# Output projection, norm and gate moved from the routing stage into the last attention units

## The chip, the cores and the metric

The kernel runs on one core of a Trainium2 chip. The metric is the device time of one execution in microseconds (us), of which three were taken for the kernel before; their median is the number to compare. Beside them one execution was profiled.

## What is computed

2048 tokens of 256 features. First a graph layer (a dense 2048 x 2048 adjacency, a row sum and a self product) and a residual; then a layer norm gives `xn2`, and this block, in the reference's words cut to what matters here:

```python
q, k, v = x @ Wq + bq, x @ Wk + bk, x @ Wv + bv      # 8 heads of 32
attn = softmax(q @ k.T / sqrt(32))
o = (attn @ v) @ Wo + bo
h = layernorm(x + o) * ln1_g + ln1_b
probs = softmax(h @ gate_W + gate_b)                 # 8 experts
idx, gw = argmax(probs), max(probs)
out = (gelu(h @ W1[idx] + b1[idx]) @ W2[idx] + b2[idx]) * gw
```

The value bias `bv` isn't added to v; since the softmax rows sum to one, `bv @ Wo + bo` is added as one row after the output projection.

## The kernel before

The program is four stages, each a block of five engine programs with a barrier between blocks: the graph layer with the projections, attention (`phase_attend`, from line 468), routing (`phase_route`, from line 814) and experts (`phase_experts`, from line 1125). Engines run their own lists in order; semaphores join them.

**Attention.** 32 units (`UNITS`), unit u being head u // 4 and row group u % 4 of 512 rows. In unit u PE takes 16 score tiles of unit u (line 683, three PSUM banks `ps_e`) and, between them, 16 products for the maxima of unit u + 2 (line 623, banks `ps_m`), which VectorE reduces (line 747). ScalarE takes the exponentials (line 729) into a ring of three groups of four tiles; PE multiplies each group with v (`values`, line 640, bank `ps_o`), POOL adds pairs of its tiles (line 600), and PE sums the pairs (line 653, `ps_d`). The last group's values stand at j == 1 of the next unit, the second half of the sums at j == 5, the addition over column tiles at j == 8 (line 662), after which VectorE divides (lines 770 and 774) and SP stores the unit's output to memory in four pieces (line 559). In the last two units there are no maxima left to take. Beside all this, each unit takes one 128 x 1024 piece of expert weights apart into two halves of half precision: SP loads it into `stage` (line 545), POOL scales it (line 592), ScalarE rounds it (line 720), POOL subtracts (line 608). SP's list is one queue: per unit the scores' completion, then query and key loads, the row of maxima, the stores of the unit before and the next weight piece. The weights of the routing stage are loaded by `load_route_weights` (line 801) after the first row of maxima.

**Routing.** SP loads for each of the four row groups the attention outputs (`ot_b`, line 881) and the rows of xn2 (`xr_all`, line 883), then the experts' second bias (line 885). PE makes the bias row in two products (line 1052), VectorE adds `bo` (line 934), and POOL adds the result to each group's rows (line 908). Then per tile of 128 rows: PE projects (line 1061, two banks), VectorE adds (line 945) and takes statistics (line 938); per group VectorE joins them (lines 954 and 956), POOL raises the variance to -1/2 (line 900), VectorE centres and scales (lines 960 and 967), SP stores the rows (line 888), PE transposes each tile (line 1070), ScalarE copies it (line 1117) and PE multiplies by the gate (line 1077). Groups 0 and 1 are projected first, groups 2 and 3 each behind the gates of an earlier one. POOL makes the constants (lines 912 to 925) behind the last additions. When all 16 gates are done VectorE adds the gate bias (line 985, the logits) and goes through a chain of small steps: the expert and gate weight of each token (the latter stored as a column of `hx`, line 891), counts, places, the inverted list (`from_row`, `to_row`, line 1034) and the packed list of experts (`packed_e`, line 1045).

**Experts.** 23 slots of 128 tokens. POOL gathers the rows of `hx` of the first five slots (line 1181), and SP copies the slot's two W1 halves inside SBUF (line 1171) with two buffers; PE transposes the tokens (line 1207), multiplies up (line 1212) and down (line 1218); later slots are gathered when an earlier one is through.

## Time and profile before

| | |
|---|---|
| median of 3 runs | 855.88 us (852.6 to 856.15) |
| profiled execution | 857.44 us, span on the core 855.7 us |
| mean granted clock of PE | 0.934 |
| busy share of the span | PE 86%, PEld 41%, DVE 68%, ACT 53%, POOL 62% |
| attention, first score to last value product | 142.6 to 626.2 us |
| an ordinary unit, 575.5 to 590.7 us | 15.2 us: PE 14.30, DVE 11.83, ACT 10.19, POOL 12.44 busy |
| routing block | 634.9 to 701.1 us |
| experts | from 701.4 us to the end |

The span is the time from the first to the last instruction in the profile; the execution's own time has some 2 us around it. A busy PE is not a PE at its peak, since products overlap. PE, DVE (VectorE), ACT (ScalarE), POOL (GpSimd) and SP (SyncE) are the engines, PEld the weight loads of PE; a name with q behind it is an engine's own sequencer.

### The profile page before, as it was taken

What the parts mean: (1) busy time and instruction counts of PE and PEld (TensorE: products, weight loads), DVE (VectorE), ACT (ScalarE), POOL (GpSimd) and SP (SyncE); (2) the same over time, 40 slices, a digit from 0 to 9 for tenths busy, and PEclk for the clock granted to TensorE, in tenths of its full rate; (3) what the DMA queues carried; (4) which work ended last, traced back from release to release, by engine and by line L of the source; (5) the groups of instructions that cost most, each with busy time, mean ns of one, the idle gap of its engine ahead of it and who ended that gap; (6) DMA issues with size and microseconds to landing.
All of it is one profiled execution on the core that took longest, in us unless ns stands there. A gap on an engine that the chain in (4) does not pass through costs nothing. (4 is left out here: it accounts for less than half of the span.)

```text
span 855.7 us, 14801 instructions
## 1 busy us (share of the span) xinstructions
PE 732.0 (86%) x5083; PEld 352.7 (41%) x5083; DVE 579.9 (68%) x1175; ACT 454.0 (53%) x935; POOL 528.5 (62%) x380
## 2 busy tenths in 40 slices
PE   3599859999999999999999999999857836999996
PEld 1377622222222222222222222222125726999885
DVE  5889428877777777777877778777105753656553
ACT  1568511766676676766766666666720104444431
POOL 2268741788787887878878788887935210333332
PEclk9699975999999999999999999999977758999999
DMA  9877341121211212111121111211025226676660
GB/s 331 319 253 240 115 139 38 52 63 33 84 34 41 76 34 76 41 54 63 35 64 52 56 43 54 63 34 56 28 85 189 65 46 242 238 263 253 233 247 15
DMA packets 64697, 95.09 MB, mean 111 GB/s; under 512 B 11884, under 2 KB 51760, under 8 KB 62448
## 3 DMA queue, kind: packets, MB, share of 16 engines
q1 hardware_dynamic: 61680, 86.00, 29.8%
q0 software_dynamic: 2944, 8.14, 3.2%
q8 instruction: 42, 0.69, 0.3%
q14 instruction: 31, 0.25, 0.1%
HBM read 55.24 MB, written 15.61 MB: 83 GB/s over the span
## 5 line engine op out<-in xcount | busy, mean ns | idle before, releaser
L747 DVE TENSOR_REDUCE max_part<-ps_m 128x1 f32<-128x512 f32 x512 | 322.1, 682 | 82.1 <-PE ps_m L623 80.0
L729 ACT ACTIVATE p_ring<-ps_e 128x512 f32<-128x512 f32 x512 | 275.9, 607 | 184.9 <-PE ps_e L683 184.8
L600 POOL TENSOR_TENSOR pair_sum<-p_ring 128x1024 f32<-128x1024 f32 x128 | 298.8, 2355 | 102.5 <-PE ps_d L653 82.9
L623 PE MATMUL ps_m<-k_st,q_st 96*128 96x512 f16 x512 | 202.8, 398 | 25.5 <-DVE max_part L747 17.1
L683 PE MATMUL ps_e<-q_st,k_st 98*128 98x512 f16 x512 | 194.9, 386 | 1.3 <-ACT p_ring L729 1.3
L640 PE MATMUL ps_o<-p_ring,v_all 128*32 128x512 f32 x1024 | 136.8, 607 | 6.5 <-ACT p_ring L729 2.1
L683 PEld LDWEIGHTS ps_e<-q_st,k_st 98*128 98x128 f16 x512 | 49.5, 98 | 165.0 <-ACT p_ring L729 70.2
L623 PEld LDWEIGHTS ps_m<-k_st,q_st 96*128 96x128 f16 x512 | 50.5, 99 | 95.9 <-DVE max_part L747 56.8
L1274 ACT ACTIVATE hid<-ps_h,b_b 128x128 f32<-128x128 f32 x184 | 52.5, 370 | 70.3 <-DVE b_b L1292 49.9
L1187 POOL DMA_INDIRECT out<-out_b,to_row x23 | 25.4, 1105 | 93.2 <-DVE out_b L1316 91.6
L653 PE MATMUL ps_d<-pair_sum,ones_b 128*32 128x512 f32 x512 | 66.7, 592 | 2.3 <-POOL pair_sum L600 2.3
L1212 PE MATMUL ps_h<-th,w1h_b 128*128 128x128 f16 x368 | 51.2, 221 | 6.3 <-DVE tl L1286 4.2
L1212 PE MATMUL ps_h<-tl,w1h_b 128*128 128x128 f16 x368 | 51.2, 221 | 0.0
L1212 PE MATMUL ps_h<-th,w1l_b 128*128 128x128 f16 x368 | 51.2, 221 | 0.0
L1218 PE MATMUL ps_y<-w2h,hid_h 128*128 x184 | 50.2, 273 | 0.0
L1218 PE MATMUL ps_y<-w2h,hid_l 128*128 x184 | 50.2, 273 | 0.0
L1218 PE MATMUL ps_y<-w2l,hid_h 128*128 x184 | 50.2, 273 | 0.0
L770 DVE RECIPROCAL inv<-ps_d 128x128 f32<-128x128 f32 x32 | 29.9, 935 | 22.9 <-PE ps_d L662 22.9
L640 PEld LDWEIGHTS ps_o<-p_ring,v_all 128*32 128x32 f32 x1024 | 20.2, 108 | 52.6 <-ACT p_ring L729 39.8
L1301 DVE TENSOR_SCALAR hid_h<-hid 128x512 f16<-128x512 f32 x46 | 19.5, 424 | 31.6 <-ACT hid L1274 29.2
L286 DVE CUSTOM_DVE_ANT_0 junk_v<-adj_b,xn 128x2048 f32<-128x2048 int32 x16 | 36.6, 2287 | 5.0 <-issue 4.4
L1181 POOL DMA_INDIRECT tok<-hx_scratch,from_row x23 | 22.6, 981 | 28.0 <-POOLq L816 21.3
(186 smaller groups left out, 985.9 us busy)
## 6 DMA issues: line engine op xcount, KB each, us to landing
adj_b<-in_adj SPq DMA_DIRECT2D x16, 1024.0 KB, 8.0
stage<-in_W SPq DMA_DIRECT2D x32, 512.0 KB, 3.9
w1h_b<-w1h SPq DMA_DIRECT2D x23, 512.0 KB
w1l_b<-w1l SPq DMA_DIRECT2D x23, 512.0 KB
k_st<-kh_scratch SPq DMA_DIRECT2D x24, 128.0 KB, 2.5
q_st<-qh_scratch SPq DMA_DIRECT2D x96, 32.0 KB, 2.0
x_all<-in_x SPq DMA_DIRECT2D x4, 512.0 KB, 5.6
kh_scratch<-qk SPq DMA_DIRECT2D x32, 64.0 KB, 2.5
```

Source lines behind the costliest of these rows:

```text
L286: nc.vector.tensor_tensor_reduce(out=junk_v[:, :], in0=adj_b[:, t % RING, :], in1=xn0[:, :], scale=1.0, scalar=0.0, op0=ALU.mult, op1=ALU.add,
L600: nc.gpsimd.tensor_tensor(pair_sum[:, g % 2, :, :], tiles[:, 0:2, :], tiles[:, 2:4, :], ALU.add).then_inc(pairs_added, 1)
L623: nc.tensor.matmul(ps_m[n % BANKS][:, :], q_st[0:QW, c, (j // NG) * P:(j // NG + 1) * P], k_st[0:QW, head % 2, (j % NG) * GW:(j % NG + 1) ...
L640: m = nc.tensor.matmul(ps_o[i * HD:(i + 1) * HD, :], v_all[:, KG * g + i, u // NG, :], p_ring[:, n % RING, i, :], start=g == 0, stop=g == ...
L653: m = nc.tensor.matmul(ps_d[i * HD:(i + 1) * HD, :], ones[:, :], pair_sum[:, i // 2, i % 2, :], start=half == 0, stop=half == 1, skip_grou ...
L683: nc.tensor.matmul(ps_e[n % BANKS][:, :], k_st[0:QM, head % 2, j * P:(j + 1) * P], q_st[0:QM, c, :], start=True, stop=True).then_inc(score ...
L729: nc.scalar.activation(p_ring[:, n % RING, j % KG, :], ps_e[(NT * u + j) % BANKS][:, :], ACT.Exp, scale=SCALE / MS).then_inc(probs_ready, 1)
L747: nc.vector.tensor_reduce(max_part[:, j:j + 1], ps_m[n % BANKS][:, :], AX.X, ALU.max).then_inc(piece_max, 1)
L770: nc.vector.reciprocal(inv[:, :], ps_s[:, P:2 * P]).then_inc(inv_ready, 1)
L1212: return nc.tensor.matmul(ps_h[f // HALF][:, (f % HALF) * P:(f % HALF + 1) * P], w1_b[w][:, s % 2, kc, f * P:(f + 1) * P], x[:, s % 2, kc ...
L1218: return nc.tensor.matmul(ps_y[s % 2][:, 0:D], hid16[x][:, s % KEPT, f * P:(f + 1) * P], T[w][:, bass.ds(e, 1), f, :].rearrange("p a d -> ...
L1274: last = nc.scalar.activation(hid[:, f, :], ps_h[half][:, (f % HALF) * P:(f % HALF + 1) * P], ACT.Gelu_apprx_tanh, bias=b1_b[:, s % 2, f:f ...
```

## The change

- The projection, the residual sum, the norm, the store of the rows, the transposes and the gates of all four groups stand in the attention block now, with the logits as its last step. Group 0's projection is in unit 30 and group 1's in unit 31, at j = 2, 3, 6 and 7; the turns and gates of group 0 are in unit 31; groups 2 and 3 come behind the last unit.
- SP loads the rows of xn2 and the outputs in the same queue, group by group, from unit 29 on. The rows lie in `stage`, in an unused key buffer and in a free slot of the ring; the outputs lie in the v columns of heads 0 to 3.
- The bias row is made once, in unit 0 at j = 3, and added by PE as a third product of each tile (a row of ones times the bias row). POOL's additions go.
- The weight pieces run two units ahead, so that the last two units have none.
- The constants of the routing stage and b2's load begin with the routing block; the first VectorE steps no longer wait for them.
- `from_row` is made before `to_row`, the eight steps of `slot_w` after it, and POOL issues the first five gathers in the routing block, behind the landing of the gate column.

```diff
+        LATE = UNITS - 2
+        W_AHEAD = 2
+        bv_col, wo, gate_w, rows, gate_b, w_in = (T[n] for n in ("bv_col", "wo", "gate_w", "rows", "gate_b", "w_in"))
+        logits = T["logits"]
+        ht_b = sb("ht_b", [P, 2, KC, P])
+        stats, mv = sb("stats_c", [P, GT, 6]), sb("mv_c", [P, NT, 2])
+        var, rstd = sb("var_c", [P, NT]), sb("rstd_c", [P, NT])
+        last_ring = p_ring[:, (GROUPS * UNITS - 3) % RING, :, :].rearrange("p a q -> p (a q)")
+        rows_of = [buf.rearrange("p (t d) -> p t d", d=D) for buf in
+                   (stage[:, :], k_st[:, 0, :].bitcast(F32), last_ring[:, 0:GT * D], last_ring[:, GT * D:2 * GT * D])]
+        BOTH = 2 * GT
+        ps_wo, ps_ht = ([bank[n][:, 0:D] for bank in (ps_m, ps_e)] for n in range(2))
+        ps_gate = ps_m[2][:, 0:NT * E]
+        ones_row = sb("ones_row", [1, P])
...
+        def late_bank(banks, t):
+
+            return banks[t % 2 if t >= BOTH else 0]
+
+        def o_piece(g, kc, i):
+
+            return v_all[:, g % 2 * KC * GT + kc * GT + i, 0:D // 2 // HD, :].rearrange("p h d -> p (h d)")
...
+            def load_rows(g):
+                if g == 0:
+                    sp.wait_ge(w_split, 4 * E)
+                elif g >= 2:
+                    sp.wait_ge(values_done, GROUPS * UNITS - 2)
+                    sp.wait_ge(pairs_added, GROUPS * UNITS - 2)
+                sp.dma_start(rows_of[g], dr["xn2"][g * GW:(g + 1) * GW, :].rearrange("(t p) d -> p t d", p=P)).then_inc(xr_in[g], 16)
+
+            def load_output(g):
+                sp.wait_ge(values_done, GROUPS * (UNITS - NG))
+                sp.wait_ge(o_stored, 16 * GT * (UNITS - NG + g + 1))
+                if g >= 2:
+                    sp.wait_ge(wo_done, GT * (g - 1))
+                for kc in range(KC):
+                    first = g % 2 * KC * GT + kc * GT
+                    sp.dma_start(v_all[:, first:first + GT, 0:D // 2 // HD, :].rearrange("p t h d -> p t (h d)"),
+                                 dr["ot"][g, :, kc * P:(kc + 1) * P, :].rearrange("t p q -> p t q")).then_inc(ot_in[g], 16)
+
+            def store_h(g):
+                sp.wait_ge(h_ready, GT * (g + 1))
+                sp.dma_start(dr["hx"][g * GW:(g + 1) * GW, 0:D].rearrange("(t p) d -> p t d", p=P),
+                             rows_of[g]).then_inc(h_stored, 16)
+
             load_k(0)
             for u in range(3):
                 load_q(u)
             load_weights(0)
             store_row(0)
+            load_weights(1)
             load_route_weights(sp, T, dr)
+            load_weights(2)
             for u in range(UNITS):
                 if u:
                     sp.wait_ge(scores_done, NT * u)
@@ -574,18 +628,32 @@
                     load_k(u // NG + 1)
                 if u + 1 < UNITS:
                     store_row(u + 1)
+                if u == UNITS - 1:
+                    store_h(0)
+                    load_rows(2)
+                    load_rows(3)
                 if u:
                     store_output(u - 1)
-                if u + 1 < UNITS:
-                    load_weights(u + 1)
+                if u + 1 + W_AHEAD < UNITS:
+                    load_weights(u + 1 + W_AHEAD)
+                if u == LATE - 1:
+                    load_rows(1)
+                    load_rows(0)
+                if u >= LATE - 1:
+                    load_output(u - LATE + 1)
             store_output(UNITS - 1)
+            load_output(NG - 1)
+            for g in range(1, NG):
+                store_h(g)
+            sp.wait_ge(h_stored, 16 * NG)
...
+            def weights_lo(b):
+                hi, lo = halves(b)
+                pool.wait_ge(w_hi, b + 1)
+                nc.gpsimd.tensor_tensor(lo, stage[:, :], hi, ALU.subtract).then_inc(w_split, 1)
+
+            def rstd_of(g):
+                q = slice(g * GT, (g + 1) * GT)
+                pool.wait_ge(var_ready, g + 1)
+                nc.gpsimd.tensor_tensor(rstd[:, q], var[:, q], T["minus_half"][:, 0:GT], ALU.pow).then_inc(rstd_ready, 1)
+
+            for b in range(W_AHEAD):
+                scale_weights(b)
+                weights_lo(b)
+            scale_weights(W_AHEAD)
             for u in range(UNITS):
                 add_pairs(u, 0)
                 add_pairs(u, 1)
-                hi, lo = halves(u)
-                pool.wait_ge(w_hi, u + 1)
-                nc.gpsimd.tensor_tensor(lo, stage[:, :], hi, ALU.subtract).then_inc(w_split, 1)
+                if u + W_AHEAD < UNITS:
+                    weights_lo(u + W_AHEAD)
+                if u == LATE:
+                    rstd_of(0)
                 add_pairs(u, 2)
+                if u == UNITS - 1:
+                    rstd_of(1)
                 add_pairs(u, 3)
-                if u + 1 < UNITS:
-                    scale_weights(u + 1)
+                if u + 1 + W_AHEAD < UNITS:
+                    scale_weights(u + 1 + W_AHEAD)
+            rstd_of(2)
+            rstd_of(3)
...
+                if n == 0:
+                    pe.wait_ge(bias_ready, 1)
...
+            def bias():
+                pe.wait_ge(w_in, 16 * N_ROUTE)
+                pe.wait_ge(bv_ready, 1)
+                for kc in range(KC):
+                    m = nc.tensor.matmul(ps_o[:, 0:D], ht_b[:, 0, kc, :], wo[:, kc, :], start=kc == 0, stop=kc == KC - 1)
+                m.then_inc(bias_done, 1)
+
+            def project(t):
+                g, i = t // GT, t % GT
+                pe.wait_ge(ot_in[g], 16 * KC)
+                if t == 0:
+                    pe.wait_ge(piece_max, NT * UNITS)
+                if t:
+                    pe.wait_ge(y_ready, t - 1 if t > BOTH else t)
+                bank = late_bank(ps_wo, t)
+                for kc in range(KC):
+                    nc.tensor.matmul(bank, o_piece(g, kc, i), wo[:, kc, :], start=kc == 0, stop=False)
+                nc.tensor.matmul(bank, ones_row[:, :], rows["bo"][0:1, :], start=False, stop=True).then_inc(wo_done, 1)
+
+            def turn_row(t):
+                pe.wait_ge(h_ready, t + 1)
+                if t:
+                    pe.wait_ge(ht_ready, t - 1 if t > BOTH else t)
+                for kc in range(KC):
+                    m = nc.tensor.transpose(late_bank(ps_ht, t)[:, kc * P:(kc + 1) * P], rows_of[t // GT][:, t % GT, kc * P:(kc + 1) * P],
+                                            ident[:, :])
+                m.then_inc(h_turned, 1)
+
+            def gate(t):
+                pe.wait_ge(ht_ready, t + 1)
+                for kc in range(KC):
+                    m = nc.tensor.matmul(ps_gate[:, t * E:(t + 1) * E], ht_b[:, t % 2, kc, :], gate_w[:, kc, :],
+                                         start=kc == 0, stop=kc == KC - 1)
+                m.then_inc(gate_done, 1)
+
+            def turn_and_gate(t):
+                turn_row(t)
+                if t:
+                    gate(t - 1)
...
+                    if u == 0 and j == 3:
+                        bias()
+                    if u >= LATE and j in (2, 3, 6, 7):
+                        project(GT * (u - LATE) + (2, 3, 6, 7).index(j))
+                    if u == UNITS - 1 and j in (10, 11, 14, 15):
+                        turn_and_gate((10, 11, 14, 15).index(j))
             values(UNITS - 1, GROUPS - 1)
+            for t in range(2 * GT, 3 * GT):
+                project(t)
             sums(UNITS - 1, 1)
             over_column_tiles(UNITS - 1)
+            for t in range(GT, 2 * GT):
+                turn_and_gate(t)
+            for t in range(3 * GT, NT):
+                project(t)
+            for t in range(2 * GT, NT):
+                turn_and_gate(t)
+            gate(NT - 1)
...
+            def keep_turned(t):
+                act.wait_ge(h_turned, t + 1)
+                if t >= 2:
+                    act.wait_ge(gate_done, t - 1)
+                else:
+                    act.wait_ge(bias_done, 1)
+                nc.scalar.activation(ht_b[:, t % 2, :, :].rearrange("p a b -> p (a b)"), late_bank(ps_ht, t),
+                                     ACT.Copy).then_inc(ht_ready, 1)
+
+            for b in range(W_AHEAD):
+                weights_hi(b)
             for u in range(UNITS):
                 for j in range(NT):
                     n = GROUPS * u + j // KG
@@ -732,10 +886,15 @@
                         copy_values(u - 1)
                     if j == 6 and u:
                         copy_sums(u - 1)
-                    if j == 7:
-                        weights_hi(u)
+                    if j == 7 and u + W_AHEAD < UNITS:
+                        weights_hi(u + W_AHEAD)
+                    if u == UNITS - 1 and j in (11, 12, 15):
+                        keep_turned((11, 12, 15).index(j))
             copy_values(UNITS - 1)
+            keep_turned(3)
             copy_sums(UNITS - 1)
+            for t in range(GT, NT):
+                keep_turned(t)
...
+            def make_bias():
+                dve.wait_ge(bias_done, 1)
+                nc.vector.tensor_tensor(rows["bo"][:, :], ps_o[:, 0:D], rows["bo"][:, :], ALU.add).then_inc(bias_ready, 1)
...
+            def sum_rows(g):
+
+                dve.wait_ge(xr_in[g], 16)
+                for t in range(g * GT, (g + 1) * GT):
+                    dve.wait_ge(wo_done, t + 1)
+                    nc.vector.tensor_tensor(rows_of[g][:, t % GT, :], late_bank(ps_wo, t), rows_of[g][:, t % GT, :],
+                                            ALU.add).then_inc(y_ready, 1)
+                    if t > g * GT:
+                        statistics(t - 1)
+                statistics((g + 1) * GT - 1)
...
+                if u >= LATE:
+                    sum_rows(u - LATE)
                 for j in range(NT):
+                    if u == 0 and j == 0:
+                        spread_bv()
+                    if u == 0 and j == 4:
+                        make_bias()
                     if u + 2 < UNITS:
                         reduce_piece(u + 2, j)
                     if j == 7 and u + 1 < UNITS:
@@ -791,7 +999,19 @@
                         normalise(u - 1)
                 if u + 2 < UNITS:
                     join_maxima(u + 2)
+                if u >= LATE:
+                    centre(u - LATE)
+                    scale_shift(u - LATE)
+            sum_rows(2)
             normalise(UNITS - 1)
+            centre(2)
+            scale_shift(2)
+            sum_rows(3)
+            centre(3)
+            scale_shift(3)
+            dve.wait_ge(gate_done, NT)
+            nc.vector.tensor_tensor(logits[:, :, :], ps_gate.rearrange("p (t e) -> p t e", e=E),
+                                    gate_b[:, :].unsqueeze(1).to_broadcast([P, NT, E]), ALU.add).then_inc(row_mv, 1)
...
+            pool.wait_ge(h_stored, 16 * (NG + 1))
+            pool.wait_ge(rows_known, 1)
+            for s in range(AHEAD):
+                pool.indirect_dma_start(T["tok"][:, s, :], None, dr["hx"],
+                                        bass.IndirectOffsetOnAxis(ap=T["from_row"][:, s:s + 1], axis=0)).then_inc(
+                                            T["tok_in"][s], 16)
...
+            dve.wait_ge(consts, N_CONST)
             link(nc.vector.tensor_tensor(eq[:, :, :], eq[:, :, :], ids, ALU.mult))
...
+            nc.vector.tensor_scalar(T["from_row"][:, :], ps_i[:, 0:SLOTS], 1.0, -1.0, ALU.max, ALU.add).then_inc(rows_known, 1)
             link(nc.vector.tensor_scalar(spare[:, :], ps_i[:, 0:SLOTS], 0.0, FAR, ALU.is_equal, ALU.mult))
             nc.vector.scalar_tensor_tensor(T["to_row"][:, :], ps_i[:, 0:SLOTS], -1.0, spare[:, :], ALU.add,
                                            ALU.add).then_inc(chain, 1)
             link.n += 1
-            link(nc.vector.tensor_scalar(T["from_row"][:, :], ps_i[:, 0:SLOTS], 1.0, -1.0, ALU.max, ALU.add))
-
+            link(nc.vector.tensor_scalar(slot_w[:, 0, :], iota["pack"][:, :], 0.0, 1.0, ALU.mult, ALU.add))
+            for n in range(1, PACK):
+                link(nc.vector.tensor_scalar(slot_w[:, 0, n:], slot_w[:, 0, n:], float(E), None, ALU.mult))
...
-            pool.wait_ge(T["h_stored"], 16 * (NG + 1))
-
             def gather(s):
-                if s >= AHEAD:
-                    pool.wait_ge(out_ready, s - AHEAD + 1)
+                pool.wait_ge(out_ready, s - AHEAD + 1)
...
-            for s in range(AHEAD):
-                gather(s)
```

## Rows read from the trace of the kernel before

**Rows 1.** The page, 40 slices, PE and its clock; then windows (us; PE, PEld, DVE, ACT, POOL busy, clock).

```profile
PE   3599859999999999999999999999857836999996
...
PEclk9699975999999999999999999999977758999999
...
605.50:618.30 12.80, 10.41 (x68) 2.39 (x71) 1.71 (x4) 9.34 (x19) 11.61 (x7) 1.00 0.15 46
678.00:681.50 3.50, 2.88 (x24) 2.61 (x24) 3.46 (x14) 1.53 (x4) 1.18 (x1) 0.97 0.37 127
```

**Rows 2.** Timeline of PE, units 30 and 31: start us, us, operation, idle before.

```profile
599.02 0.82 PE L683 MATMUL ps_e<-q_st,k_st 98*128 98x512 f16 x3
...
604.78 0.64 PE L662 MATMUL ps_d<-od_raw,add_up 128*32 128x256 f32 x8
...
625.10 1.07 PE L640 MATMUL ps_o<-p_ring,v_all 128*32 128x512 f32 x8 [0.96 <-ACT p_ring L729]
628.49 1.06 PE L653 MATMUL ps_d<-pair_sum,ones_b 128*32 128x512 f32 x8 [2.32 <-POOL pair_sum L600]
```

**Rows 3.** Timeline of DVE: before unit 0, and the routing stage.

```profile
144.19 1.92 DVE L747 TENSOR_REDUCE max_part<-ps_m 128x1 f32<-128x512 f32 x3
...
681.27 1.67 DVE L967 SCALAR_TENSOR_TENSOR v_all<-v_all,rstd_c,row_ln_b 128x256 f32<-128x256 f32 x4
...
687.62 0.29 DVE L985 TENSOR_TENSOR logits<-ps_gate,gate_b_t 128x128 f32<-128x128 f32 x1 [2.93 <-PE ps_gate L1077]
...
700.91 0.17 DVE L1045 CAST packed_e<-slot_f 128x3 int32<-128x3 f32 x1
```

**Rows 4.** The chain that ended last: the first expert product.

```profile
709.38 2.73 PE ps_h L1212 x24
```

**Rows 5.** Timeline of SP's queue: start us, us of issuing, transfer.

```profile
139.37 0.57 SPq L811 DMA_DIRECT2D b_rows_t<-in_b  x1
...
593.65 1.71 SPq L559 DMA_DIRECT2D ot_scratch<-o_unit_t  x4
...
632.81 1.69 SPq L559 DMA_DIRECT2D ot_scratch<-o_unit_t  x4
...
690.66 0.36 SPq L891 DMA_DIRECT2D hx_scratch<-gw  x1
702.59 0.57 SPq L1171 DMA_DIRECT2D w1h_b<-w1h  x1
```

**Rows 6.** DMA issues, 590 to 720 us: count, KB each, us from issue to landing.

```profile
ot_b<-ot_scratch SPq DMA_DIRECT2D x8, 256.0 KB, 3.4
xr_all<-xn_scratch SPq DMA_DIRECT2D x4, 512.0 KB, 5.9
hx_scratch<-v_all SPq DMA_DIRECT2D x4, 512.0 KB, 4.6
...
stage<-in_W SPq DMA_DIRECT2D x2, 512.0 KB, 3.9
b_bc<-in_b SPq DMA_DIRECT2D x1, 1024.0 KB, 8.7
ot_scratch<-o_unit_t SPq DMA_DIRECT2D x16, 16.0 KB, 1.5
...
hx_scratch<-gw SPq DMA_DIRECT2D x1, 8.0 KB, 8.7
```

**Rows 7.** Timeline of PE, the output projection.

```profile
651.33 1.99 PE L1061 MATMUL ps_wo<-wo_t,ot_b 128*128 128x256 f32 x8 [1.91 <-DVE v_all L945]
...
671.19 5.33 PE L1061 MATMUL ps_wo<-wo_t,ot_b 128*128 128x256 f32 x16
```

**Rows 8.** Timeline of POOL, the constants; then the five gathers grouped.

```profile
669.87 0.20 POOL L912 MEMSET ones_c<- 128x128 f16 x1
...
672.45 0.19 POOL L925 CAST iota_f_pack<-iota_i_pack 128x8 f32<-128x8 int32 x1
...
L1181 POOL DMA_INDIRECT tok<-hx_scratch,from_row x5 | 5.0, 1003 | 22.5 <-POOLq L816 21.3 <-issue 1.2
```

More of the change, by code:

```diff
@@ L39 @@
 PR = 8
+AHEAD = 5
 KG = P // HD
@@ new lines, in centre @@
+            def centre(g):
+                q = slice(g * GT, (g + 1) * GT)
+                for t in range(g * GT, (g + 1) * GT):
+                    dve.wait_ge(row_stats, t + 1)
+                    nc.vector.bn_aggr(mv[:, t, :], stats[:, t % GT, :]).then_inc(row_mv, 1)
+                dve.wait_ge(row_mv, GT * (g + 1))
+                nc.vector.tensor_scalar(var[:, q], mv[:, q, 1], EPS, None, ALU.add).then_inc(var_ready, 1)
+                for t in range(g * GT, (g + 1) * GT):
+                    row = rows_of[g][:, t % GT, :]
+                    nc.vector.scalar_tensor_tensor(row, row, mv[:, t, 0:1], rows["ln_g"][:, :],
+                                                   ALU.subtract, ALU.mult).then_inc(centred, 1)
@@ L776, in _, with scale_shift @@
+            def scale_shift(g):
+                dve.wait_ge(rstd_ready, g + 1)
+                for t in range(g * GT, (g + 1) * GT):
+                    dve.wait_ge(centred, t + 1)
+                    row = rows_of[g][:, t % GT, :]
+                    nc.vector.scalar_tensor_tensor(row, row, rstd[:, t:t + 1], rows["ln_b"][:, :],
+                                                   ALU.mult, ALU.add).then_inc(h_ready, 1)
             nc.vector.tensor_reduce(add_up[:, :], ident[:, :].rearrange("p (g d) -> p d g", d=HD), AX.X,
@@ L1001, in _ @@
             nc.vector.reciprocal(gw[:, :], den[:, :]).then_inc(gw_ready, 1)
+            link(nc.vector.tensor_scalar(row_mid[:, :], iota["row"][:, :], -MID, None, ALU.add))
             dve.wait_ge(counted, 1)
@@ L1148, in phase_experts @@
         ps_y, ps_h = [ps("ps_y0"), ps("ps_y1")], [ps("ps_h0"), ps("ps_h1")]
[L1149 removed]
+        scattered = [sem("scattered0"), sem("scattered1")]
         w1_in = [sem("w1_in0"), sem("w1_in1")]
@@ L1357, in phase_rest @@
                 T["b2_bc"] = inner.enter_context(nc.sbuf_tensor("b2_bc", [P, E, D], F32))
+                T["tok"] = inner.enter_context(nc.sbuf_tensor("tok", [P, AHEAD, ROW], F32))
+                T["tok_in"] = [inner.enter_context(nc.semaphore(f"tok_in{n}")) for n in range(AHEAD)]
                 phase_route(nc, T, dr)
```

171 lines of the change are left out of this document (21 added, 150 removed).

## The prediction

> **What bounds the kernel now.** I began with the page's 40 slices: attention is one long stretch at a full clock, then come some five slices in which every engine is half idle, then the experts. In attention the PE line stands at 9 throughout [rows 1], so PE sets the pace of an ordinary unit. The window of one of the last two units, which have no maxima to take, shows PE at 10.4 of 12.8 us and VectorE at 1.7, while POOL (11.6), with its weight halving, is nearly the bound [rows 1]. So there is a little free PE and much free VectorE in two units. The timelines then give the cost of the stretch behind them: the last value product ends at 626.2 [rows 2], the logits at 687.9 [rows 3], 61.7 us in which groups pass one behind the other through PE, VectorE, POOL and back. From the logits to the first expert product it is another 21.5 us [rows 3, 4], a chain of small VectorE steps, then gathers and weight loads. A change of these two stretches is worth what it takes off the chain; anything put into units 30 and 31 is paid by PE.
>
> Four terms make the sum, each an interval of before against the same interval after.
>
> **1. Start of attention.** The route weights must now be in before unit 0, since the bias row is made there. Before, the last of the eight was issued at 139.37 [rows 5]; with 3.9 us, the landing of a stage load [rows 6], it is in by about 143.3, and VectorE comes to the place at 144.19 [rows 3]. Now a 512 KB stage load goes ahead of them: 0.4 us of issue and at most the transfer's part of its 3.9 us, so VectorE waits 0.3 to 2 us, and PE about 1 us, since it has three score banks. The bias product is four records: 0.23 us each at the full clock, 1.99 us for eight [rows 7], twice that at the half clock that PE has there (the 5 in the seventh slice of the PEclk line [rows 1]), so 1.8. The two first weight pieces cost nothing: POOL and ScalarE are idle while VectorE takes 32 maxima. If that cover were short, the first exponentials would wait. Term: **+2.7** (0.9 to 4).
>
> **2. From the third score of unit 30 to the last value product.** Before 27.15 us, 599.02 to 626.17 [rows 2]. PE's own work in it, by the same rows with the overlapping tails off, is 30 scores at 0.22, 8 value products and 4 sums at 1.0, two additions over column tiles at 0.6: 19.9 (with a turn of maxima), the rest is waiting for exponentials. Added are 8 projection tiles of six records (two products and the bias row), 48 at 0.23, 11.0 us; then four transposes and three gates, 22 records of which 24 kept PE busy 2.9 us at nearly full clock [rows 1], 2.6. Together 33.5, and PE is the bound. Waits that I add:
> - The projection of group 0 stands at the third score. The output of unit 28 is stored from 593.65, 1.7 us of issue and 1.5 to land, 596.9 [rows 5, 6]. Two row loads of 512 KB are ahead of the output load in SP's queue. Alone an output load lands in 3.4 us, a row load in 5.9 [rows 6]; nearest here is the second, for it lies behind a megabyte. It lands near 602.3, PE wants it at 599.2: 3.0 us (0.6 to 4). Behind the waiting product stand all scores, so ScalarE and POOL starve too.
> - The same for group 1 at unit 31: normalising of unit 29, store, wait, load, against 8 scores and 3 products: 1.8 (0 to 3).
> - Groups 0 and 1 have one bank, so every second tile waits for VectorE's sum, 0.35 four times, 1.4. The transposes wait twice for ScalarE's copy, which stands behind exponentials: 2.2. Scores 12 to 15 still go at ScalarE's pace: 1.2. Together 9.6.
> Sum 43.1 (33.5 and 9.6 of waits), so **+16.0** (+11 to +20). A bound of my own choosing is the bias row, a product over one partition that no row shows: zero to 3.7 us for its 16 records of the 48. I take the full price, that of the other records with 256 columns. The Trainium skill, "TensorE: Matmul & The Clock Gate", section LDWEIGHTS, says that a weight load takes the time of its columns whatever the contraction; by it the 3.7 stand, and with a free bias row the sum would be 3.7 lower.
> The weight halving leaves units 30 and 31, but POOL is no longer last there, so I count nothing. POOL waits for the variance ahead of rstd, with a pair sum queued behind it; that sum is wanted half a unit later.
>
> **3. From the last value product to the logits.** Before 61.7. After, in order: 0.3 waiting for group 2's output; its four tiles 5.5, which now stand ahead of the sums of unit 31; sums to first store issue 4.3, 628.49 to 632.81 [rows 2, 5]; store 2.8; load 3.8 [rows 5, 6]; four tiles for group 3, 24 records where before 16 took 5.33 us, half of it at the half clock [rows 7]: 7.3; from the last record, 676.5, to the logits, 687.9, 11.4, less 1.7 for the rescaling of the group before, which is now done while group 3 is fetched [rows 3, 7]: 9.7. That is 33.7. The norms of groups 0 to 2 and twelve gates lie beside it. The store of the last group runs from 682.9 (as before), lands 4.6 us later, 687.5 [rows 3, 6], and so hides behind the gates; the new block end costs 0.6 (bounds 0.3 and the 1.5 from 701.1 to the first weight issue [rows 3, 5]). 34.3: **-27.4** (-31 to -22).
>
> **4. From the logits to the first expert product.** Before 21.5. Three pieces now differ.
> - The constants. POOL made them beside the norms, 18 operations from 669.87 to 672.6 [rows 8]; now they begin with the block, 2.8 us, and VectorE wants them after 0.9: +1.9.
> - The gathers. They need the gate column in memory. It was issued 2.75 us after the logits and lands 8.7 later [rows 5, 6], at 699.4; nobody felt it, since the block ended at 701.1 [rows 3]. Now the first gather waits for it: 2.75 + 1.9 + 8.7 = 13.35 behind the logits, 0.9 more to begin, five gathers 6.2, 5.0 busy and 1.2 between them [rows 8]: 20.45. POOL must issue all five before the block can end, so this, and not VectorE's chain (13.2, plus 1.9, plus the eight slot weights), ends the stage.
> - The weights. Their issue stands 1.5 us behind the block's end, 701.08 to 702.59, and the first product came 6.8 later, tokens included [rows 3, 4, 5]. The tokens are now there, so the weights alone decide. No row shows them alone: 3.9 us for one 512 KB load and 0.5 for the second, 4.4, is the floor (the row load of the same size took 5.9 [rows 6]), 6.8 the ceiling. I take 6.3, nearest to the same pair.
> 20.45 + 1.5 + 6.3 = 28.25: **+6.8** (+4.5 to +11). The early gathers take the tokens off the path and put their issue on it. The Trainium skill, "DMA: Bandwidth & Descriptors", section "Issuing engines are not separate DMA queues", says that DMAs begun by different engines run on the same 16 and interleave; by it the weights gain when the gathers are out of their way, and with its fit of 2.0 us plus bytes over 436 GB/s, 4.4 us for the pair (an estimate from that page), the sum would be 1.9 lower.
>
> Sum: 2.7 + 16.0 - 27.4 + 6.8 = **-1.9 us**. The profiled execution took 857.4, so 855.5 by its own time; the median of the runs is 1.5 lower, 855.9, and I forecast 854.0 against that. About 0.5%, 4.3 us, is what a measurement of this kernel can tell from no change.
>
> **Rivals.**
> - Faster: the output loads are in time. For it speaks that an output load alone lands in 3.4 us [rows 6]; then 4.2 us of the waits go, the last four tiles stay at full clock (-1.7), and the weight pair takes 4.4 (-1.9): -9.7, 846.
> - Slower: SP's one queue. Every output load stands behind its store's landing, and group 2's behind a further megabyte of rows. If those of groups 1, 2 and 3 land like a row load, 5.9 and not 3.4 [rows 6], each adds 2.5, all on PE's path, and the engine, idle that long, falls to half its clock for a few tiles, 1.5: +9.0, so +7.1 and 863. It decides once the second load is later than 3.4 by about 2 us. Against it: the groups 1 and 3 have no rows ahead.
> - The gate column behind b2's megabyte: b2 is now issued at the block's start and takes up to 8.7 us [rows 6], the column 4.65 later in the same queue. Were it to begin only then, +4.3: 858. Against it: b2's 8.7 were measured beside two other loads.
> - The early gathers do what they are named for: were the five issued before VectorE's chain ends, 4 us of term 4 would go, 850. Against it stands the 8.7 us landing.
>
> **How the numbers follow.** The sum with its near variants, the late gate column among them, holds 0.42; faster by more than 0.5% 0.37, of which the loads in time have 0.25 and the early gathers 0.12; slower by more than 0.5%, by SP's queue or by the column together with a larger stall, 0.21. The range takes in both ends: 845 to 864; the likeliest case's own is 850 to 859.
>
> **What the profile would show.** PE idle ahead of the first projection tile for 3 us and scores of unit 30 late (term 2 right); units 30 and 31 together near 43 us; the logits some 34 us behind the last value product; VectorE waiting 1.9 us for the constants; POOL's fifth gather as the last instruction of the routing block, and the first expert product waiting for w1l, not for tokens. I am wrong if the projection tiles fit beside the scores with units near 13 us, if the gate column lands within 5 us, or if the weight pair is in before 5.

## The result: slower by 3%, with the profile after

The changed kernel takes 881.5 us, median of four runs (878.7 to 885.5), against 854.2 us (849.8 to 856.2) for the kernel before: a ratio of 1.033, 95% interval 1.026 to 1.040. The forecast was 854.0 us within 845 to 864, so it was wrong by 27 us. The profiled execution took 885.5 us, of which 883.8 are span, 28.1 more than the span before; its mean granted clock was 0.905.

The page's slices of the kernel after, to be read against [rows 1]:

```profile
PE   3599859999999999999999999998887925999996
...
PEclk9699956999999999999999999996785556999999
```

In the last units and behind them, from the 28th slice on, PE stands at 8, 8, 8, 7 and 9: it is busy. But the clock line falls to 6 there and then to 5, where 9 and 7 stood. The windows of the same kernel say it plainly (stretch and its length in us; busy time of PE, PEld, DVE, ACT, POOL with the number of records, which are the instructions that the profile shows; granted clock; share and GB/s of the DMA engines):

```profile
603.48:616.00 12.52, 12.38 (x34) 4.95 (x35) 1.18 (x3) 1.99 (x4) 0.71 (x1) 0.50 0.01 1
616.00:630.00 14.00, 11.64 (x65) 3.71 (x63) 7.17 (x22) 7.79 (x15) 9.25 (x5) 0.98 0.20 60
...
659.50:672.10 12.60, 12.59 (x24) 6.69 (x24) 4.07 (x9) 0.28 (x2) 0.66 (x1) 0.50 0.00 0
684.90:697.50 12.60, 12.60 (x24) 6.69 (x24) 1.94 (x5) 0.00 (x0) 0.00 (x0) 0.50 0.30 60
```

The last two are the four projection tiles of group 2 and of group 3, 24 records each (a product of these tiles shows as two records). PE is busy for 12.6 of 12.6 us at a granted clock of 0.50, its level of 1.2 GHz. Before, 16 records took 5.33 us and the clock rose on the way [rows 7]. In these two stretches it never rises.

The timeline of PE after, the third score of unit 30, the first projection tile and the fourth, then the first of group 1, the last value product and the tiles of group 2:

```profile
599.86 0.39 PE L811 MATMUL ps_e<-q_st,k_st 98*128 98x512 f16 x1
603.48 2.07 PE L771 MATMUL ps_m<-wo_t,v_all 128*128 128x256 f32 x4 [3.23 <-DMA v_all<-ot_scratch]
605.49 1.22 PE L772 MATMUL ps_m<-row_bo,ones_row 1*128 1x256 f32 x2
...
618.28 1.10 PE L771 MATMUL ps_m<-wo_t,v_all 128*128 128x256 f32 x4 [0.29 <-DVE stage L952]
619.31 0.69 PE L772 MATMUL ps_m<-row_bo,ones_row 1*128 1x256 f32 x2
619.94 0.39 PE L811 MATMUL ps_e<-q_st,k_st 98*128 98x512 f16 x1
...
630.59 2.08 PE L771 MATMUL ps_m<-wo_t,v_all 128*128 128x256 f32 x4 [1.96 <-DMA v_all<-ot_scratch]
...
657.21 1.65 PE L728 MATMUL ps_o<-p_ring,v_all 128*32 128x512 f32 x8
659.51 2.08 PE L771 MATMUL ps_m<-wo_t,v_all 128*128 128x256 f32 x4 [0.65 <-DMA v_all<-ot_scratch]
```

Line 772 is the bias row: both of its operands have one partition (1*128, 1x256), those of the other products shown 98 or 128. The first tile goes at the lower level, 2.07 us for four records, the fourth at the upper, 1.10. The waits are those of the forecast: 3.23 us for group 0's output (3.0), 1.96 for group 1's (1.8), 0.65 for group 2's (0.3).

The timelines of VectorE, POOL, PE and SP's queue after, from the logits to the first expert product:

```profile
707.96 0.29 DVE L1013 TENSOR_TENSOR logits<-ps_m,gate_b_t 128x128 f32<-128x128 f32 x1 [5.61 <-PE ps_m L786]
...
711.42 0.29 DVE L1118 TENSOR_TENSOR eq<-eq,iota_f_e 128x128 f32<-128x128 f32 x1 [2.03 <-POOL iota_f_pack L1100]
```

```profile
722.67 1.23 POOL L1104 DMA_INDIRECT tok<-hx_scratch,from_row  x1 [11.36 <-DMA hx_scratch<-gw]
...
727.96 0.95 POOL L1104 DMA_INDIRECT tok<-hx_scratch,from_row  x1 [0.30 <-issue]
```

```profile
737.51 0.40 PE L1283 MATMUL ps_h<-th,w1h_b 128*128 128x128 f16 x2 [4.68 <-DMA w1l_b<-w1l]
```

```profile
713.28 0.36 SPq L1081 DMA_DIRECT2D hx_scratch<-gw  x1
733.12 0.57 SPq L1247 DMA_DIRECT2D w1h_b<-w1h  x1
```

The first expert product waits for w1l, not for tokens; the fifth gather is the last instruction of the routing block on POOL; VectorE waits 2.03 us for the constants. Cut at the points of the four terms, the spans divide so (the wide row is the first experiment, below):

| stretch | forecast | after | wide row |
|---|---|---|---|
| to the third score of unit 30 | +2.7 | +0.8 | +0.1 |
| to the last value product (27.15 before) | +16.0 | 59.00, +31.9 | 45.5, +18.4 |
| to the logits (61.7 before) | -27.4 | 49.39, -12.4 | 35.3, -26.4 |
| to the first expert product (21.5 before) | +6.8 | 29.26, +7.8 | 28.6, +7.2 |
| to the end (146.3 before) | 0 | 146.3, 0 | 146.4, +0.1 |
| sum | -1.9 | +28.1 | -0.7 |

### The profile page after: what moved, and what is told of

It is laid out like the page before. It is cut to its first block and busy times, and to the rows that moved or that the text cites. A ratio compares the mean times of both kernels' runs of the same rounds, so it can differ in the third digit from the quotient of the medians.

```text
span 883.8 us, 14874 instructions
## 1 busy us (share of the span) xinstructions
PE 763.3 (86%) x5115; PEld 365.3 (41%) x5115; DVE 580.1 (66%) x1175; ACT 455.1 (51%) x935; POOL 519.7 (59%) x377
## 5 line engine op out<-in xcount | busy, mean ns | idle before, releaser
L811 PE MATMUL ps_e<-q_st,k_st 98*128 98x512 f16 x512 | 198.0, 389 | 0.5 <-ACT p_ring L883 0.5
L728 PE MATMUL ps_o<-p_ring,v_all 128*32 128x512 f32 x1024 | 138.7, 614 | 4.2
L741 PE MATMUL ps_d<-pair_sum,ones_b 128*32 128x512 f32 x512 | 69.3, 614 | 0.0
L660 POOL TENSOR_SCALAR stage<-stage 128x1024 f32<-128x1024 f32 x32 | 33.3, 1040 | 17.1 <-DMA stage<-in_W 17.1
L673 POOL TENSOR_TENSOR w1l<-stage,w1h 128x1024 f16<-128x1024 f32 x16 | 34.0, 2127 | 2.3 <-ACT w1h L863 2.3
```

Of the source, the lines that this page charges most:

```text
L728: m = nc.tensor.matmul(ps_o[i * HD:(i + 1) * HD, :], v_all[:, KG * g + i, u // NG, :], p_ring[:, n % RING, i, :], start=g == 0, stop=g == ...
L741: m = nc.tensor.matmul(ps_d[i * HD:(i + 1) * HD, :], ones[:, :], pair_sum[:, i // 2, i % 2, :], start=half == 0, stop=half == 1, skip_grou ...
L811: nc.tensor.matmul(ps_e[n % BANKS][:, :], k_st[0:QM, head % 2, j * P:(j + 1) * P], q_st[0:QM, c, :], start=True, stop=True).then_inc(score ...
```

## The experiments

Two theories stood against each other. **The clock**: the product over one partition, line 772, holds TensorE at 1.2 GHz together with the products around it, though PE is busy. **The depth of the schedule**: waits and extra records beside attention would cost this much with any bias row. Four kernels separate the two. They were measured in one batch (kernels measured together on one chip) with 25 runs of the kernel before between them, 855.5 us; the change had a batch of its own, with before at 854.2.

**The wide bias row.** The same product over 128 partitions, each giving 1/128 of the bias:

```
-        ones_row = sb("ones_row", [1, P])
+        ones_row = sb("ones_row", [P, P])
-            nc.gpsimd.memset(ones_row[:, :], 1.0)
+            nc.gpsimd.memset(ones_row[:, :], 1.0 / P)
-                nc.tensor.matmul(bank, ones_row[:, :], rows["bo"][0:1, :], start=False, stop=True)
+                nc.tensor.matmul(bank, ones_row[:, :], rows["bo"][:, :], start=False, stop=True)
```

> The changed kernel with one edit: the bias product of each tile goes over 128 partitions (ones divided by 128 times the 128 equal bias rows) instead of over one; records, columns and waits are the same. Clock theory (the products over one partition are what keeps PE at 1.2 GHz): the stretches of 24 projection records, 12.6 us each at a granted clock of 0.50 in the changed kernel, rise to the full clock after some 3 us and take 7 to 8; units 30 and 31 likewise; total 861 to 867. Rival (the waits ahead of and between the tiles set the clock, whatever the product's depth): stretches stay at 12.6, total 878 to 884.

Measured: 856.7 us (854.4 to 860.9), ratio to before 1.002 (0.9996 to 1.0045). Nothing of the schedule has changed; 25 us are gone, more than the clock theory had expected (861 to 867). Its timeline of PE, the first two tiles of group 0, then group 2's first two and group 3's first:

```profile
602.68 2.08 PE L771 MATMUL ps_m<-wo_t,v_all 128*128 128x256 f32 x4 [3.15 <-DMA v_all<-ot_scratch]
604.55 1.06 PE L772 MATMUL ps_m<-row_bo,ones_row 128*128 128x256 f32 x2
...
606.29 1.10 PE L771 MATMUL ps_m<-wo_t,v_all 128*128 128x256 f32 x4 [0.37 <-DVE stage L952]
...
645.73 1.13 PE L771 MATMUL ps_m<-wo_t,v_all 128*128 128x256 f32 x4 [1.05 <-DMA v_all<-ot_scratch]
646.70 0.60 PE L772 MATMUL ps_m<-row_bo,ones_row 128*128 128x256 f32 x2
647.13 1.03 PE L771 MATMUL ps_e<-wo_t,v_all 128*128 128x256 f32 x4
...
662.66 2.07 PE L771 MATMUL ps_m<-wo_t,v_all 128*128 128x256 f32 x4 [4.83 <-DMA v_all<-ot_scratch]
664.52 1.06 PE L772 MATMUL ps_m<-row_bo,ones_row 128*128 128x256 f32 x2
```

and its windows over each group's four tiles:

```profile
645.70:651.30 5.60, 5.57 (x28) 4.43 (x28) 4.19 (x9) 0.00 (x0) 0.86 (x1) 1.00 0.00 0
662.60:670.10 7.50, 7.44 (x24) 6.16 (x25) 1.94 (x5) 0.00 (x0) 0.00 (x0) 0.70 0.44 98
```

24 records at the upper level take 5.6 us, 0.23 each, and 7.5 where the clock first has to rise; after the change both groups took 12.6.

The timelines also show what the narrow product does and what it does not. Behind the wait for group 0's output the clock is down with either row: the first tile takes 2.08 us here and 2.07 in the change. Here the second tile, 3.6 us later, is at the upper level. In the change that tile still takes 2.05 us, and the third, 12 us after the first, is the first in which the clock rises:

```profile
607.38 2.05 PE L771 MATMUL ps_m<-wo_t,v_all 128*128 128x256 f32 x4
...
615.45 1.60 PE L771 MATMUL ps_m<-wo_t,v_all 128*128 128x256 f32 x4
```

In groups 2 and 3, where nothing but these tiles runs, it does not rise at all. So the narrow product keeps a clock that has fallen from coming back. That it can pull down a clock at its upper level is not shown: the narrow products of the third and fourth tiles of groups 0 and 1 went at the upper level (0.69 us for the two records, 1.22 at the lower level) and the clock stayed there behind them, and each low spell of the change between unit 30 and the logits begins at or within 2 us of a wait of PE.

**No bias row.** Line 772 left out and the product before it made the last; the output lacks the bias bv@Wo + bo.

> The changed kernel without the bias product; bv @ Wo + bo is left out of the sum. Clock theory: besides the 1.15 us per tile of the product, the clock rises: groups of four tiles take about 5.3 us instead of 12.6, total 853 to 860. Rival (only the added work counts): 16 times 1.15 us or 18 us go and the clock stays at 0.50, four tiles take 8 us, total 862 to 866.

Measured: 852.8 us (847.4 to 854.4), ratio 0.997 (0.9946 to 0.9992), at the lower end of what the clock theory had expected (853 to 860) and far below its rival. With one partition the row costs 28.8 us (the change was measured in another batch), with 128 it costs 4.0. The second number is not exact to the record: without the row the four tiles of group 2 took 6.7 us for 16 records, for the most part at half clock (0.54), where with the wide row 24 records took 5.6.

**The kernel before with a product over one partition.** One per projection tile, into the half of its bank that nobody reads, and its partner over 128 partitions:

```
+                    nc.tensor.matmul(ps_wo[t % 2][:, D:2 * D], ident[0:1, :], rows["bo"][0:1, :], start=True, stop=True)
                     for kc in range(KC):
                         last = nc.tensor.matmul(ps_wo[t % 2][:, 0:D], ...
```

> The kernel before with one extra product per projection tile over one partition (identity's first row times the bias row, into an unread half of the bank). Clock theory: the projection stretches of the routing stage stay at a granted clock of 0.50 (before, 671.19 to 676.5 rose to full after 2.8 us), four tiles take 12.6 us where they took 5.3, total 866 to 875. Rival (depth does not matter): the stretches rise as before, four tiles take 7 to 8 us, total 857 to 862.

> The kernel before with the same extra product over all 128 partitions. Both theories: four tiles 7 to 8 us, rising to the full clock, total 857 to 862. Only if the clock theory is wrong does this cost what the product over one partition costs.

Measured: 884.2 us (883.3 to 885.4), ratio 1.035, over one partition; 858.9 us (854.7 to 860.7), ratio 1.005, over 128. The second is where it was expected. The first is 9 us above the expected range of 866 to 875: that range was too low, as the clock stayed at half from the projection to the logits. Nothing else of the change is in either. The windows of the one over one partition, from the first projection tile on:

```profile
636.60:662.00 25.40, 25.29 (x48) 13.38 (x48) 7.00 (x23) 0.00 (x0) 8.22 (x4) 0.50 0.31 93
662.00:680.00 18.00, 16.43 (x43) 10.57 (x44) 6.63 (x21) 1.53 (x4) 3.53 (x2) 0.50 0.46 146
```

and the first of these stretches in its partner:

```profile
636.60:662.00 25.40, 20.60 (x92) 16.56 (x92) 13.35 (x43) 1.53 (x4) 11.14 (x6) 0.93 0.62 199
```

PE busy 25.29 of 25.40 us at 0.50, against 20.60 at 0.93. That settles the cause in both directions: the product over one partition alone makes the kernel before as slow as the changed one, and its removal alone mends the changed one. How few partitions are too few is not shown: no run has a product between 1 and 96 partitions in such a stretch. Nor is it shown by what the chip tells the two apart.

**Narrow rows in two groups only.** The wide row, with ones_row all zero but for a first partition of ones; groups 0 and 1 multiply that partition alone, groups 2 and 3 all 128.

> The kernel of the wide bias row with the product over one partition for groups 0 and 1 only, the eight tiles inside the last two units; groups 2 and 3 keep the product over 128 partitions. Between the wide row (856.7 us) and the change (881.5) the two traces differ by 13.5 us from the third score of unit 30 to the last value product (45.5 against 59.0) and by 14.1 behind it (35.3 against 49.4). Theory (the clock falls where the narrow products stand and comes back behind them): only the first part shows, 870 us (867 to 873), the four tiles of group 2 and of group 3 at about 6 and 7.5 us. Rival (one spell of narrow products keeps the clock down for good): near 881, tiles of 12.6 us in groups 2 and 3 too.

Measured: 869.9 us (869.4 to 871.3), ratio 1.017, as expected by the theory; before was at 855.6 in this batch. The halves of the loss add up: 13 us belong to the tiles inside the units, 12 to those behind. Its windows over group 0's first two tiles with the scores and sums behind them, and over the four tiles of group 2:

```profile
602.21:612.00 9.79, 9.65 (x27) 4.06 (x31) 1.18 (x3) 1.68 (x3) 0.00 (x0) 0.50 0.01 2
...
658.01:663.60 5.59, 5.59 (x28) 4.46 (x32) 4.13 (x9) 0.00 (x0) 0.82 (x1) 1.00 0.00 0
```

The clock comes back behind the narrow products, so it is no lasting state.

**What the rest of the change costs.** Each of these undoes or mends one part of the wide-row kernel (856.7). The gathers back at the start of the experts' stage, behind the same wait for h_stored:

> The kernel of the wide bias row (856.7 us) with one thing undone: the five first gathers are issued at the start of the experts' stage again, not in the routing block. Theory (they put their issue and the gate column's landing on the path): VectorE's chain ends the block, the packed gates are there 28.6 - 4.5 = some 17 us behind the logits instead of the gathers' end near 20.4, weights and gathers then go out together, the first expert product comes some 24.5 us behind the logits instead of 28.6: 852.5 us (850 to 855). Rival (the early gathers are worth what they cost, since the weight pair lands slower beside five gathers): 856 to 858, first product waiting for tokens or for w1l 6.8 us behind the issue.

SP's queue in another order (group 0's rows a unit earlier, into the key buffer; the rows of groups 1 to 3 behind the output loads):

> The kernel of the wide bias row (856.7 us) with SP's queue in another order: the rows of group 0 are loaded a unit earlier into the unused key buffer, those of groups 1 to 3 stand behind the output loads instead of ahead of them. Theory (term 2's waits for output loads come from the queue): the 3.15 us wait ahead of group 0's projection falls to 0.5 or less, that of group 1 (about 2) to 1, and the time to 853 us (851 to 856). Rival: the output loads are bound by the store's landing ahead of them, so the waits stay at 2 to 3 us and the time at 856.7; or ScalarE's exponentials, not PE, set the pace of units 30 and 31, and what is won at the first score is lost again before the last value product.

No product for the bias at all, but VectorE:

```
+                nc.vector.tensor_tensor(rows_of[g], rows_of[g], rows["bo"][:, :].unsqueeze(1).to_broadcast([P, GT, D]),
+                                        ALU.add).then_inc(biased, 1)
+                dve.wait_ge(biased, g + 1)
```

> The change without the product over one partition; VectorE adds the bias row to the residual rows of each group instead, one instruction of 128 x 1024 elements (about 1.1 us) ahead of the group's sums. Theory (it is the product over one partition that holds the clock, and 16 + 16 records of it are all that a bias row over 128 partitions costs): close to the kernel that leaves the bias out, 853.5 us (851 to 856), granted clock near 0.935. Rival (VectorE is on the path behind each projection, so the additions come out one for one in groups 2 and 3): 855 to 857.

And all three together, with POOL's constants ordered so that iota e, tri and ones come first and VectorE waits for the iota alone:

> All together: bias added by VectorE, gathers back at the start of the experts' stage, SP's queue in the other order, and POOL's constants in such an order that VectorE waits for one iota only. If the parts add up: 856.7 - 3 (bias row) - 4 (gathers) - 3 (queue) - 1.7 (constants) = 845 us (842 to 849), below the kernel before by over 1%. Rival (one takes the place of the other: ScalarE's exponentials set units 30 and 31, the weights' landing sets the first product whatever ends the block): 850 to 853.

Measured, with before at 856.0: 856.3, 856.9 and 856.7 us for the single ones, their intervals all within 0.999 to 1.0035 of before, so none shows by itself; 848.1 us (845.6 to 850.5) for all, ratio 0.992 (0.989 to 0.995), within its expected 842 to 849. The first three expectations missed: the times of all three are those that their rivals had named. The traces nevertheless show each part where it was looked for. (In this part and the next two, "the logits" is the first step of the routing block on them, lmax, 680.28 in the wide row's trace.) With the new queue order group 0's wait is short:

```profile
600.84 1.13 PE L774 MATMUL ps_m<-wo_t,v_all 128*128 128x256 f32 x4 [1.02 <-DMA v_all<-ot_scratch]
```

It was 3.15 with the wide row, and the logits come 3.1 us earlier than there; with VectorE's bias they come 2.9 earlier. VectorE's bias is not free, though, and so far its rival was right. Its four additions took 1.22 to 3.36 us where about 1.1 was expected, and in group 2 PE waited for VectorE ahead of the third tile, which it did not with the wide row:

```profile
649.16 1.10 PE L771 MATMUL ps_m<-wo_t,v_all 128*128 128x256 f32 x4 [1.95 <-DVE p_ring L955]
```

In both the queue's and VectorE's kernel the stretch to the first expert product is 2 us longer. The gate column took 10.4 and 10.1 us to land in this batch, 8.3 in the wide row's, and with the gathers in the routing block it gates them; for the rest, the experts' stage of these two profiled executions was 1.5 and 0.7 us longer. With the gathers back the first product comes 25.7 us behind the logits and not 28.3, but the logits came 0.8 us later and the experts' stage took 0.7 longer. Three gains of about 3 us each are smaller than what two batches differ by: one and the same kernel, the one with all mended, took 848.1 us here and 844.2 in the last batch, while the kernel before took 856.0 and 855.6.

**The column and b2's megabyte.** The wide row with the load of b2 issued behind the gate column.

> The kernel of the wide bias row with b2's megabyte issued behind the gate column and not ahead of it. Theory (the gate column's landing of 8 to 10 us is its own, 2048 pieces of 4 bytes): the column lands in 8 us or more as before, the first gather and the time stay, 856.7 us (854 to 859). Rival (it waits for b2's megabyte in the same queue, as in the third rival of the forecast): the column lands 3 us or more earlier; the first gather then goes right behind from_row, 1 us earlier, 855.5.

Measured: 861.4 us (858.0 to 865.6), 1.007 of before (1.005 to 1.010): slower than either expected. The DMA rows:

```profile
b_bc<-in_b SPq DMA_DIRECT2D x1, 1024.0 KB, 12.6
...
hx_scratch<-gw SPq DMA_DIRECT2D x1, 8.0 KB, 10.5
```

The column lands no earlier when nothing is ahead of it, so the rival of the forecast that put it behind b2 is out. b2 itself took 12.6 us behind it (4.3 ahead of it in the wide row), so the small pieces hold up what follows. Against the wide row the trace has the logits 1.4 us later (group 2's first tile went at half clock here, 2.07 us), the stretch to the first product 1.9 longer, as the column lands 2.2 later, and the experts' stage 1.4 longer. Which of these the order of the two loads caused, and which the other batch, stays open.

**Early gathers once more,** with all else mended, and its partner on the same chip:

> The kernel with all mended (VectorE's bias, queue order, order of constants), but with the five first gathers in the routing block again, on the same chip as the repeat of the kernel with all mended. Theory (the early gathers cost, because the gate column lands 8 to 10 us behind its issue and the block cannot end before the fifth gather): the logits at the same place, the first expert product 28 to 30 us behind them against 23.4, so 4 to 6 us above the repeat: 852.5 to 854.5. Rival (what is lost at the block's end comes back in the experts' stage, since tokens are there early): within 1.5 us of the repeat.

> The kernel with all mended once more (848.1 us in the other call), as the partner of the kernel with early gathers on one chip: 848 us (846 to 850.5), logits near 675.5, first expert product 23.4 us behind them.

Measured: 845.4 us (845.0 to 848.6) with the early gathers, 844.2 us (842.4 to 845.1) without, against 855.6 for the kernel before: ratios 0.988 (0.985 to 0.990) and 0.986 (0.983 to 0.988). Both are below what was expected, and the difference of the medians is the rival's (within 1.5 us). First expert products, early gathers, then without:

```profile
700.13 0.40 PE L1295 MATMUL ps_h<-th,w1h_b 128*128 128x128 f16 x2 [4.70 <-DMA w1l_b<-w1l]
```

```profile
695.79 0.37 PE L1294 MATMUL ps_h<-th,w1h_b 128*128 128x128 f16 x2 [1.46 <-DVE tl L1368]
```

The logits stand at the same place in both (lmax at 672.55 and 672.60), so the early gathers cost 4.3 us on that stretch, and 3.6 by the spans of the two profiled executions; by the medians only 1.2. Each profiled execution was the slowest of its kernel, the one with early gathers by 3.3 us over the median and its partner by 0.9, so their difference is not typical; how much is given back in the experts' stage stays open. The kernel with all mended is faster than the kernel before in both batches, by 0.8% and by 1.4%, with intervals clear of 1.

## Why the prediction was wrong, by its own steps

**The step that failed** is the pricing of the projection records in terms 2 and 3: "48 at 0.23" and the last group's "7.3", "half of it at the half clock", with the bias row as "zero to 3.7" of the same kind. It asked what a product over one partition takes, 0.23 a record. It is dearer: at the full clock 0.63 us for two, 619.31 to 619.94, where the wide row takes 0.43, 646.70 to 647.13. The Trainium skill, "TensorE: Matmul & The Clock Gate", section LDWEIGHTS, says that a weight load takes the time of its columns whatever the contraction; the trace agrees, 181 to 333 ns a load against 189 to 337 in the wide row. The extra 0.2 us is therefore not a longer load; its reason stays open. That is the small part. The step did not ask what such a product does to the records around it. At 1.2 GHz each group's 24 records took 12.6 us in place of 5.5 and 7.3, and units 30 and 31 grew by 13.5 on top. The Trainium skill, "TensorE: Matmul & The Clock Gate", Part 1, section "What's actually happening", says that "activity releases the throttle"; read as busy time, the trace speaks against it: 12.6 of 12.6 us busy at 0.50 with this row, a rise to full with the wide one. A clock at half was in the rivals only as the result of an idle engine, priced at 1.5 us; none had it with PE busy.

**Term 2, +16.0.** Without the clock's part +18.4 (the wide row). The waits were right one by one: 3.15 and 1.51 us for the two outputs (3.0 and 1.8), 0.37 to 0.46 for VectorE's sums (0.35), 2.2 for ScalarE's copies (2.2). Of the 2.4 us that are over, 1.4 are the clock again: group 0's first tile behind its wait went at half, 2.08 and 1.06 us against 1.13 and 0.60. The other 1.0 stays open.

**Term 3, -27.4.** With the wide row -26.4. The chain of store, load, tiles and norm was right. Of the 15 us that were missing, 12.4 are the tiles (5.5 became 12.6, and 7.3 became 12.6); behind them the gates went at half clock too.

**Term 1, +2.7.** +0.8 at the third score of unit 30. VectorE waited 1.0 us (forecast 0.3 to 2) and the bias product took 1.9 (1.8), but the stage had also begun 0.85 us earlier (first maxima product at 121.97 against 122.82). The sum, 1.7, is within the bounds.

**Term 4, +6.8.** +7.8, for the reasons given: the constants 2.0 (1.9); first gather 14.4 behind the logits (14.25), 9.1 of it the column. Two sizes behind it were off and cancelled: the weights' issue followed the last gather's end by 4.2 us, not 1.5 (with the gathers out of the block it was 1.5 behind the packed gates, so the gathers hold the block's end); and the pair landed in 4.4, not 6.3. That is also one of the forecast's own signs of being wrong ("if the weight pair is in before 5"). The 6.3 was taken near the 6.8 of before, which was no landing of weights: there, and again with the gathers back in the experts' stage, the first product waited for VectorE's copy of the tokens. Before, then the wide row with the gathers back:

```profile
709.38 0.37 PE L1212 MATMUL ps_h<-th,w1h_b 128*128 128x128 f16 x2 [1.41 <-DVE tl L1286]
```

```profile
706.72 0.37 PE L1282 MATMUL ps_h<-th,w1h_b 128*128 128x128 f16 x2 [1.55 <-DVE tl L1356]
```

So what the pair needs beside five gathers is at most 6.8 us, but how much less no trace shows, and that it gains by their absence is not shown. The fit in the Trainium skill, "DMA: Bandwidth & Descriptors", section "Anatomy of one DMA — SWDGE (gpsimd) path", which it gives for DMAs of GpSimd, makes the pair 4.4 us (an estimate from that page); the trace agrees for these of SyncE, 4.39.

**The rivals.** Output loads in time: no, but made so by the queue order they gave 3.1 us to the logits, near the 4.2 named. SP's queue as the slower case: no, the output loads of groups 1 to 3 landed in 3.1 to 3.4, not in 5.9. Column behind b2: refuted. Early gathers: no, three of the five were issued only after VectorE had packed the gates.

## What to carry to other kernels

A bias folded in as a product over one partition looks free, but once the clock had fallen behind a wait it kept TensorE at half its clock with all the records around it, 25 us here; fill the partitions (1/128 in each) or let VectorE add it, and read the granted clock beside the busy time before calling an engine the bound. When work is moved under another stage, price the moved records at the clock that the mixture will get, not at that of the row they came from. Gains of a few microseconds each are to be summed and measured together, beside their partners in the same batch: three that could not be seen alone made, with a fourth, 0.8 to 1.4% together.

## What the runs showed of the hardware

- Busy is not warm: PE busy 25.29 of 25.40 us at a granted clock of 0.50, with 16 of 48 records over one partition; 0.93 with the same records over 128. Short products did it too: in the kernel before with the product over 128 partitions, PE was busy 7.70 of 7.70 us with transposes and gates, from 675.30 us on, at 0.50.
- A store of 2048 pieces of 4 bytes lands 8.0 to 10.5 us after its issue, and differs by batch (8.0 to 8.3 in one, 10.1 to 10.4 in the next, 8.9 to 10.5 in the last); a megabyte behind it in the same queue took 12.6 us, and 4.3 to 5.5 ahead of it.
- Where the block ended with five indirect gathers, the next block's first issue stood 4.2 us behind the end of the last of them; without them, 1.5 us behind VectorE's last step.
- The weight load of a product over one partition took 181 to 333 ns, that of the same product over 128 partitions 189 to 337, yet two records of the first took 0.63 us at the full clock and two of the second 0.43.
